# Vision-tower layer with attention and routed experts: the embedding computed one tile ahead, front loads in order of use, shared-expert units interleaved with the last attention tiles, routing cut into pieces

### Which function is being tuned?

```python
h = einsum('bnp,dp->bnd', patches, W) + b                 # 768 -> 256
h = concatenate([cls_tok, h], axis=1)                     # 37 tokens per image
# attention on x = layernorm(h), 4 heads of 64
q, k, v = split(x @ Wq.T), split(x @ Wk.T), split(x @ Wv.T)
attn = softmax(where(causal, q @ k.T, min)) @ v
sq = elu(q) + 1.0
A_mem = (sq @ mem) / (sq @ z + 1e-6)
g = sigmoid(betas)
h = h + (g * A_mem + (1 - g) * attn) @ Wo.T + bo
# feed-forward on x = layernorm(h)
shared = silu(x @ shared_w1.T) @ shared_w2.T              # 256 -> 1024 -> 256
top_k_gates, top_k_idx = top_k(x @ gate_w.T, 2)
gates = softmax(top_k_gates)
selected = sum over the 2 experts e of gates[e] * (silu(x @ experts_w1[e].T) @ experts_w2[e].T)
h = h + shared + selected
```

### What was edited?

- Front loads: patches of tile 0, embedding weights, their bias, patches of tile 1, then identity, projection weights, output bias, patches of tile 2; each group has a semaphore of its own.
- The embedding of tile s+1 is issued in step s, and all but tile 0 go to bank 1. The output bias is added into `h` in place.
- Weight chunks: 13 in the front part (before 16), 9 among the shared units, 14 among the slot tiles (two in each of the first seven).
- The pipelined front ends after step 11; the rest of attention is written out, with halves of shared units 0 to 3 between its pieces. The shared units' high halves of the hidden layer move from DVE to ACT, and their down projection accumulates three 256-column products in one place, so that one DVE instruction evicts it.
- Routing is cut into pieces between the halves of units 3 to 7; `fill_values` runs on DVE instead of GpSimd.
- The last slot step issues two down chunks after each of its first four up chunks, and DVE evicts tile 24 before it splits the hidden layer of tile 25.

```diff
-        FRONT_CHUNKS = EARLY * CHUNKS
         STEPS = NT + 5
 
-        STEP_CHUNKS = [0, 1, 2] + [1] * (NT - 2) + [2, 1, 1, 0]
-        assert sum(STEP_CHUNKS) == FRONT_CHUNKS and len(STEP_CHUNKS) == STEPS
+        STEP_CHUNKS = [0, 0, 0, 1, 1, 2, 2, 2, 2, 2, 1]
+        STEP_CHUNKS += [0] * (STEPS - len(STEP_CHUNKS))
+        FRONT_CHUNKS = sum(STEP_CHUNKS)
+        assert FRONT_CHUNKS <= EARLY * CHUNKS
...
-        LATE_SHARED = [0] + [1] * (UNITS - 1)
-        LATE_SLOT = [2, 2, 2, 2, 2, 1, 0]
+        LATE_SHARED = [0, 0, 0, 0, 1, 1, 1, 2, 2, 2]
+        LATE_SLOT = [2, 2, 2, 2, 2, 2, 2]
         LATE_COUNTS = LATE_SHARED + LATE_SLOT
         assert FRONT_CHUNKS + sum(LATE_COUNTS) == NCHUNK
...
+        def embed_bank(t):
+            return bank[1][0:T, D:2 * D] if t else bank[4][0:T, 0:D]
+
...
+        def rows_bank(t):
+            return bank[3] if t < NT - 3 else bank[0]
+
+        def up_bank(n, half_):
+            return 1 + 4 * half_ if n < UNITS else 2 * (n % 2) + half_
+
+        def down_bank(n):
+            if n >= UNITS:
+                return 5 + n % 2
+            return 6 if n >= 5 and n % 2 else 2
...
-            for dst, src in ((s_eb[0:T], embed_bias), (s_id, ident),
-                             (s_wqk.rearrange("p a b c -> p (a b c)"), w_qk),
-                             (s_wv.rearrange("p a b -> p (a b)"), w_v), (s_ob[0:T], out_bias)):
-                sp.dma_start(dst, src).then_inc(consts_in, 16)
+            sp.dma_start(s_eb[0:T], embed_bias).then_inc(bias_in, 16)
             load_patches(1)
+            sp.dma_start(s_id, ident).then_inc(ident_in, 16)
+            sp.dma_start(s_wqk.rearrange("p a b c -> p (a b c)"), w_qk).then_inc(project_in, 16)
+            sp.dma_start(s_wv.rearrange("p a b -> p (a b)"), w_v).then_inc(project_in, 16)
+            sp.dma_start(s_ob[0:T], out_bias).then_inc(out_bias_in, 16)
+            load_patches(2)
...
-                if step + 2 < NT:
-                    load_patches(step + 2)
+                if step + 3 < NT:
+                    load_patches(step + 3)
...
+                pe.wait_ge(h_ready, min(t + 2, NT))
...
-                if t >= 5:
-                    pe.wait_ge(h2_ready, t - 4)
-                if t >= 1:
-                    pe.wait_ge(h_ready, t)
+                if t >= 2:
+                    pe.wait_ge(xln_t_ready, t - 1)
                 for k in range(PC):
-                    mm = nc.tensor.matmul(bank[4][0:T, 0:D], s_patch[:, t % 2, k], s_we[:, k],
+                    mm = nc.tensor.matmul(embed_bank(t), s_patch[:, t % 2, k], s_we[:, k],
...
+            def shared_down(n, half_):
+
+                m = tokens_of(n)
+                pe.wait_ge(lo_ready, 2 * n + half_ + 1)
+                if half_ == 0:
+                    if n == 0:
+                        pe.wait_ge(prob_t_ready, NT)
+                    elif n < 5:
+                        pe.wait_ge(y_scaled, n)
+                    elif n == 5:
+                        pe.wait_ge(top_done, NT)
+                        pe.wait_ge(v_copied, NT)
+                    else:
+                        pe.wait_ge(y_scaled, n - 1)
+                for c in range(4 * half_, 4 * half_ + 4):
+                    at = 2 * KC * CHUNK + c * 2 * D
+                    for hid, w in ((hid_hi, 0), (hid_hi, 1), (hid_lo, 0)):
+                        mm = nc.tensor.matmul(bank[down_bank(n)][0:m, 0:D], hid[:, n % 2, c * P:c * P + m],
+                                              weights[:, at + w * D:at + (w + 1) * D],
+                                              start=(c == 0 and hid is hid_hi and w == 0),
+                                              stop=(c == HC - 1 and hid is hid_lo))
+                if half_:
+                    mm.then_inc(y_ready, 1)
...
+            for s in range(NT + 1):
+                if 0 <= s - 3:
                     turn_prob(s - 3)
-                if 0 <= s - 1 < NT:
+                if 0 <= s - 1:
                     turn_xln(s - 1)
-                if s < NT:
-                    embed(s)
-                if 0 <= s - 4 < NT:
+                if 0 <= s - 4:
                     turn_attn(s - 4)
-                if 0 <= s - 2 < NT:
+                if 0 <= s - 2:
                     scores(s - 2)
-                if 0 <= s - 1 < NT:
+                if s == 0:
+                    embed(0)
+                if s + 1 < NT and s != 1:
+                    embed(s + 1)
+                if 0 <= s - 1:
                     project(s - 1)
-                if s == NT + 1:
-                    project_out(s - 4)
-                if 0 <= s - 3 < NT:
+                if s == 1:
+                    embed(s + 1)
+                if 0 <= s - 3:
                     mix_values(s - 3)
                 if s < NT and 0 <= s - 5:
                     turn_rows(s - 5)
-                if 0 <= s - 4 < NT and s != NT + 1:
+                if 0 <= s - 4:
                     project_out(s - 4)
-                if s == STEPS - 2:
-                    pe.wait_ge(attn_ready, NT)
-                    wait_split(pe, CHUNKS)
-                    shared_up(0)
-                if s >= NT and s - 5 < NT:
+                if s == NT:
...
+            turn_prob(NT - 2)
+            turn_attn(NT - 3)
+            scores(NT - 1)
+            project_out(NT - 3)
+            shared_up(0, 0)
+            shared_up(0, 1)
+            turn_prob(NT - 1)
+            mix_values(NT - 2)
+            turn_rows(NT - 4)
+            shared_up(1, 0)
+            logits(NT - 4)
+            shared_up(1, 1)
+            turn_attn(NT - 2)
+            mix_values(NT - 1)
+            project_out(NT - 2)
+            shared_down(0, 0)
+            turn_attn(NT - 1)
+            shared_down(0, 1)
+            project_out(NT - 1)
+            turn_rows(NT - 3)
+            shared_up(2, 0)
+            logits(NT - 3)
+            shared_up(2, 1)
+            turn_rows(NT - 2)
+            shared_down(1, 0)
+            shared_down(1, 1)
+            turn_rows(NT - 1)
+            logits(NT - 2)
+            shared_up(3, 0)
+            logits(NT - 1)
+            shared_up(3, 1)
+            for n in range(4, UNITS):
+                shared_down(n - 2, 0)
+                shared_down(n - 2, 1)
+                if n == 8:
+                    inverse()
+                shared_up(n, 0)
+                if n == 4:
                     ranks()
-                if n < UNITS - 1:
-                    down(n - 1, (n - 1) % 2, tokens_of(n - 1), 0)
-                if n == 5:
-                    inverse()
+                shared_up(n, 1)
...
+            shared_down(UNITS - 2, 0)
             rows_of(0)
-            down(UNITS - 2, (UNITS - 2) % 2, tokens_of(UNITS - 2), 0)
+            shared_down(UNITS - 2, 1)
             pe.wait_ge(experts_known, 1)
             know(0)
             know(1)
             wait_split(pe, 2 * CHUNKS)
             slot_up(0, base_of[0])
             rows_of(1)
-            down(UNITS - 1, (UNITS - 1) % 2, tokens_of(UNITS - 1), 0)
+            shared_down(UNITS - 1, 0)
+            shared_down(UNITS - 1, 1)
+            pe.wait_ge(y_scaled, UNITS - 1)
...
-            for j in range(1, SLOT_TILES):
+            def last_slot(j):
+
+                this_expert, last_expert = base_of[j], base_of[j - 1]
+                n, b = UNITS + j, j % 2
+                pe.wait_ge(x_t_ready, j + 1)
+                for c in range(HC):
+                    up_chunk(n, b, P, this_expert, c)
+                    if c < HC // 2:
+                        down_chunk(n - 1, 1 - b, P, last_expert, 2 * c)
+                        down_chunk(n - 1, 1 - b, P, last_expert, 2 * c + 1)
+
+            for j in range(1, SLOT_TILES - 1):
                 slot_step(j)
+            last_slot(SLOT_TILES - 1)
             down(UNITS + SLOT_TILES - 1, (SLOT_TILES - 1) % 2, P, base_of[SLOT_TILES - 1])
...
+            def shared_hi(n, half_):
+
+                m = tokens_of(n)
+                act.wait_ge(hid_acted, 2 * n + half_ + 1)
+                if n >= 2 and half_ == 0:
+                    act.wait_ge(y_ready, n - 1)
+                src = act_out[:, half_].rearrange("p (a b) -> p a b", b=P)[:, :, 0:m]
+                dst = hid_hi[:, n % 2, half_ * 512:half_ * 512 + 512].rearrange("p (a b) -> p a b", b=P)[:, :, 0:m]
+                nc.scalar.mul(dst, src, H_SCALE).then_inc(hi_ready, 1)
...
                     copy_xln_t(s - 1)
+                if 0 <= s - 4:
+                    copy_attn_t(s - 4)
+                for c in chunks_at(s):
+                    split_hi(c)
+                if 0 <= s - 2:
+                    exps(s - 2)
                 if s < NT and 0 <= s - 5:
                     norm2(s - 5)
-                if 0 <= s - 4 < NT:
-                    copy_attn_t(s - 4)
-                if 0 <= s - 2 < NT:
-                    exps(s - 2)
-                if 0 <= s - 1 < NT:
+                if s < NT:
+                    norm1(s)
...
+                if s == NT:
```

(286 more changed lines are left out.)

127 lines of the change are left out of this document (42 added, 85 removed).

### What did one profiled run look like?

One profiled execution on the slowest core, in us unless ns is written; L12 is line 12 of the kernel. 1 busy time (PEld: TensorE's weight loads), 2 busy tenths in 40 slices (PEclk: granted clock), 3 DMA queues, 4 the chain that ended last, 5 costly groups with the idle time before them and its releaser, 6 DMA issues.

```text
span 371.5 us, 9355 instructions
## 1 busy us (share of the span) xinstructions
PE 325.2 (88%) x3278; PEld 265.6 (71%) x3278; DVE 244.5 (66%) x552; ACT 160.4 (43%) x359; POOL 160.6 (43%) x232
## 2 busy tenths in 40 slices
PE   3489989999999776689799999999999999999950
PEld 2367878787788575668588887777787777788730
DVE  0128878777877757789998779974654655555540
ACT  1136557765658764333323556633323323333300
POOL 0234456577565226006817124555445345344221
PEclk9789999999999859699999999999999999999995
DMA  7554323433222400645367657333232232332221
GB/s 256 152 190 159 97 86 118 119 117 113 78 82 83 137 24 28 209 164 131 83 116 205 152 147 199 58 58 44 45 58 41 50 58 34 54 52 38 30 28 14
DMA packets 18322, 36.33 MB, mean 98 GB/s; under 512 B 3269, under 2 KB 10920, under 8 KB 18280
## 3 DMA queue, kind: packets, MB, share of 16 engines
q1 hardware_dynamic: 11848, 27.71, 23.4%
q0 software_dynamic: 6432, 8.03, 14.6%
HBM read 28.52 MB, written 7.21 MB: 96 GB/s over the span
## 4 chain that ended last, share of the span: by engine, by line
PE 57%; DVE 16%; POOL 7%; ACT 7%; issue 6%; DMA 3%; SPq 1%; DVEq 0%; ACTq 0%; POOLq 0%
PE bank L654 18%; PE bank L667 12%; PE bank L669 6%; PE bank L525 5%; PE bank L436 3%; POOL weights L887 3%; ACT weights L701 3%; PE bank L474 2%; PE bank L607 2%; DMA weights<-in_out_bias 2%; DVE weights L1096 2%; PE bank L514 2%; DVE weights L994 2%; DVE hid_lo L1090 2%; POOL weights L889 1%
## 5 line engine op out<-in xcount | busy, mean ns | idle before, releaser
L654 PEld LDWEIGHTS bank<-x_t,weights 128*128 x1200 | 84.3, 98 | 26.0
L654 PE MATMUL bank<-x_t,weights 128*128 128x128 f16 x1200 | 99.8, 219 | 0.0
L791 ACT ACTIVATE act_out<-bank 128x512 f32<-128x512 f32 (+2 forms) x72 | 42.3, 588 | 117.4 <-PE bank L654 81.5
L667 PE MATMUL bank<-weights,hid_hi 128*128 x200 | 76.3, 382 | 0.0
L969 POOL DMA_INDIRECT out_rows<-y,add_id x26 | 42.4, 1629 | 73.8 <-DVE y L1261 64.7
L1088 DVE TENSOR_SCALAR hid_hi<-act_out 128x512 f16<-128x512 f32 (+2 forms) x72 | 31.2, 433 | 51.0 <-ACT act_out L791 50.9
L669 PE MATMUL bank<-weights,hid_lo 128*128 x200 | 54.5, 273 | 0.0
L1090 DVE SCALAR_TENSOR_TENSOR hid_lo<-act_out,hid_hi 128x512 f16<-128x512 f32 (+2 forms) x72 | 50.1, 696 | 2.5
L1096 DVE SCALAR_TENSOR_TENSOR weights<-stage,weights 128x1024 f16<-128x1024 f32 x36 | 43.6, 1226 | 4.6 <-ACT weights L755 4.5
L436 PE MATMUL bank<-weights 128*111 128x256 f32 x132 | 35.3, 423 | 8.5 <-DMA weights<-in_w_embed 5.7
L755 ACT ACTIVATE weights<-stage 128x1024 f16<-128x1024 f32 x36 | 37.0, 1046 | 0.0
(11 more groups left out here) (133 smaller groups left out, 518.4 us busy)
## 6 DMA issues: line engine op xcount, KB each, us to landing
stage<-in_w_ffn SPq DMA_DIRECT2D x36, 512.0 KB, 4.5
weights<-in_patches SPq DMA_DIRECT2D x11, 333.0 KB, 3.0
x_rows<-rows SPq DMA_DIRECT2D x11, 111.0 KB
out_rows<-weights SPq DMA_DIRECT2D x10, 111.0 KB
out_rows<-y POOLq DMA_DIRECT2D x9, 119.0 KB, 3.5
weights<-in_w_embed SPq DMA_DIRECT2D x1, 768.0 KB, 4.5
weights<-in_w_qk SPq DMA_DIRECT2D x1, 512.0 KB
slot_rows<-x_rows,gather_id POOLq DMA_INDIRECT x26, 3.6
```

What stands on the lines that cost most here:

```text
L654: mm = nc.tensor.matmul(o, weights[:, bass.ds(base + 2 * k * CHUNK + 2 * (col - col % D) + w * D + col % D, P)], x_t[:, b, (2 * x + k) * P ...
L667: nc.tensor.matmul(bank[5 + b][0:m, :], hid_hi[:, b, c * P:c * P + m], weights[:, bass.ds(at, 2 * D)], start=(c == 0), stop=False)
L791: nc.scalar.activation(d_, s_, ACT.Silu, scale=1.0 / (X_SCALE * W_SCALE)).then_inc(hid_acted, 1)
```

### What were the times without the change?

| | before |
|---|---|
| median of 3 | 374.34 us (372.99 to 374.45) |
| profiled execution | 373.42 us, its span 371.5 us |
| PE busy | 325.2 us (88%) |
| PEld busy | 265.6 us (71%) |
| DVE busy | 244.5 us (66%) |
| ACT busy | 160.4 us (43%) |
| POOL busy | 160.6 us (43%) |
| mean granted TensorE clock | 0.95 of 2.4 GHz |

### Did it help?

The kernel now needs 4.3% less time.

The changed kernel takes 357.1 us (median of 4, 356.52 to 359.86) against 373.66 us for the kernel before in the same comparison: ratio 0.957, 95% interval 0.952 to 0.963. It is 16.6 us faster, where 23.5 us were forecast (351 us), and lies inside the forecast range.

A forecast was written before the change was run, and what follows sets the result against it. TensorE was taken to bound most of the kernel, leaving its idle time, low-clock time and the program's ends to win: 7 + 2 + 15 + 3 - 3.5 = 23.5 us, so about 351 us, range 343 to 361.

The forecast's parts named there:

- The join: Last attention tiles and shared units, 120 to 200 us: shared halves fill idle time and low clock, DVE is relieved; 15 us.
- The head: Program start: loads in order and an embedding ahead take the 8.05 us load and 4.82 us embedding off the path; about 7 us.
- The steady front: Pipelined front, TensorE busy for 96.58 of 104 us: earlier exponentials and embeddings give only about 2 us more.
- The wait ahead of slot step 7: Slot tiles: all 36 chunks wanted, last two split after tile 5's eviction; TensorE stalls about 3.5 us, a loss.
- The end: Last slot tiles: tile 24's eviction ahead of tile 25's split lets the last addition come earlier; about 3 us.
- slow case: Joined orders: TensorE, ACT, DVE wait mutually, 2.5 us at each of 20 halves; about 378 us; over 0.5% slower, chance 0.03.

### Why the direction was right and the gain a third smaller

The main cause of the gain is the join of the shared expert's first units with the last attention tiles. Undone alone, with all else of the change kept, it cost 14.5 us: 371.64 us against 357.1 (13.5 us when each is set against the kernel before in its own comparison). So about 14 of the 16.6 us hang on it. The last attention tiles are a chain of small operations on DVE, ACT and GpSimd between TensorE's pieces. In the kernel before TensorE was busy there for only 27.28 of 38 us and its granted clock fell to 0.73 on average, between the two levels of 2.4 and 1.2 GHz; with shared halves in the gaps it is busy for 35.92 of 40 us and the clock stays at 1.00. With attention first it was busy for 29.24 of the same 40 us at 0.75. That is 6.7 us more idle time, and an estimated 7.3 us at the low clock (a quarter of 29.24), together 14.0 us. TensorE's waits from 104 to 150 us, first with attention first, then in the changed kernel (time in all, times, longest):

```profile
PE bank L471 <- DVE rows L1182: 4.2, 3, 2.2
PE bank L529 <- ACT x_t L826: 3.0, 4, 1.1
...
```

```profile
PE bank L529 <- ACT x_t L826: 1.8, 2, 1.1
PE bank L435 <- DVE weights L1178: 1.5, 2, 0.8
PE bank L471 <- DVE rows L1194: 1.2, 2, 0.7
...
```

Term by term, against the sum 7 + 2 + 15 + 3 - 3.5:

1. **The join (15 us forecast): undersized.** From attention's tile 6 to the first slot tile the changed kernel gained 22.8 us. The forecast had seen 22 us of idle time and low clock there and left 7 of them to the chains of small operations. The join alone is 14.2 us of the 22.8 at that place; the high halves of the hidden layer on ACT are 3.2 us (3.4 to 4.6 us in the total); the remaining 5 to 6 us were not taken apart by a run: the single eviction, the routing in pieces and the embedding one tile ahead were not undone alone. A likely part is the last steps of attention, which no longer hold an embedding: with attention first and the shared units after, the last tile's combine (where DVE joins the memory values and the attention output) still came 5.4 us earlier than before (134.42 against 139.81).

2. **The head (7 us forecast) was wrong.** It took the chain's 8.05 us of loading as a wait to be removed. The row was real, but it ran beside the first embedding, which started at 5.71 us when its own weights came and ended at 10.84; the eviction came at 11.44. With the loads in order and nothing else, the eviction came 1.2 us earlier, 0.7 of them because the first embedding itself ended earlier in that execution, and the kernel took 0.3% less. The embedding of 4.82 us between the first two normalisations was likewise only moved: TensorE must still do it. In the changed kernel it runs in the wait for the first normalisation, and the first combine of attention comes 1.3 us earlier, not 7; it came as early with the loads in order and nothing else (40.92 us, changed kernel 40.96). So nothing shows a gain of the embedding ahead at the start. That it comes back at the end of the pipeline, where a step is short of it, fits the 5.4 us of the last combine, and was not run alone.

3. **The steady front (2 us forecast) was 0, and less.** The lead of 1.3 us at tile 0 was gone at tile 6 (104.24 against 104.27 us), and was lost at once: from the combine of tile 0 to that of tile 1 the kernel before took 8.19 us, the changed one 9.84, and no run shows why. The new order shortens a later step from 10.83 to 9.8 us; but five steps now split two weight chunks instead of one and took 10.69 us. With one chunk in each step tile 6's combine came at 99.82 us. In the steps with two chunks, the chain goes through DVE's two chunk splits and the attention combine to TensorE's transposition of the result, here one step of the changed kernel:

```profile
80.05 1.28 DVE weights L1228 x2
81.33 0.91 issue
...
82.87 0.43 DVE weights L1169
83.29 0.34 DVE weights L1176
...
83.66 0.44 DVE weights L1178
...
84.14 0.41 PE bank L435 x2
```

   But the five chunks had to be split somewhere. Among the shared units three of them stood ahead of the routing tables and held up the first gather, TensorE waited for it for 3.9 us and ran at the low clock after it, 7.8 us in all were lost there, and the kernel took 360.74 us. A chunk moved is paid where it lands.

4. **The wait ahead of slot step 7 (3.5 us forecast): it came, and was twice that size.** All 36 chunks are demanded there, and the last two are split after tile 5's eviction. TensorE stood idle for 4.8 us, since DVE also had the second hidden half of tile 6 ahead of the eviction, and then ran at the low clock (granted clock 0.50 from 231 to 236 us): its groups of six took 0.64 us instead of 0.34. Together 7.0 us, measured by taking the late chunks away: the stretch from slot tile 6 to 7 fell from 12.76 to 5.74 us. The Trainium skill, page "TensorE: Matmul & The Clock Gate", section "HAM oscillation — how this bites in real kernels", describes this as a wait that makes the following work start at the low rate, beyond the idle time itself; this trace agrees, with 4.8 us idle and 2.2 us after it. The kernel as a whole gained only 3.6 us by that removal (353.51 us; 4.6 us by the ratios to the kernel before), as 2.4 us came back as a late first gather.

5. **The end (3 us forecast): 0.6 us against the kernel before, counted from the second activation of slot tile 24 to the end of the span.** The forecast took the last addition to come earlier by as much as the eviction, and it did not. Tile 24's eviction did come 2.7 us earlier beside tile 23's. But each addition to the output waits for the one before it to land and starts about 4.5 us after it (337.22, 341.77, 346.21), and the addition of tile 23 had not moved against that activation; the last addition came 0.9 us earlier against it. With the end as before in the changed kernel the trace showed 1.3 us more, and the time did not differ (357.58 us). The Trainium skill, page "DMA: Bandwidth & Descriptors", section "Rules for kernel authors", says why a kernel keeps such additions in line: an accumulating DMA reads its destination and writes it later, so what another access writes to the same bytes in between is lost, and the kernel must wait for the earlier DMA's semaphore. The trace shows that wait (3.00 and 2.90 us of GpSimd's idle time end at the DMA before); what happens without it was not run.

In sum, measured in the traces: 0 for head and steady front, 22.8 for the stretch of the join, 0.7 lost within slot tile 3 (the lead fell from 22.3 to 21.6 us between its two activations), 0.5 in slot tile 0, 7.0 lost ahead of slot step 7, and about 1.4 won over the rest of the slot tiles and the end, 16 us. The forecast's 351 us was 6 us off, while four of its five terms were off by a factor of two or more: 9 us too much at the front, 8 too little at the join, 3.5 too little for the stall and over 2 too much at the end. That the total came within the range is in part luck, since the errors of front and join cancelled.

The forecast's slow case was added up wrong: 2.5 us lost at each of 20 halves are 50 us, which gives about 401 us and not 378. It did not come: TensorE was busy for all 45 us of the shared units.

### What carries over to other kernels?

- Fill the draining tail of a software pipeline with independent work of the next stage: with attention first TensorE was idle for 10.8 of 40 us at a mean clock of 0.75, with shared halves in the gaps for 4.1 us at 1.00, and no other part of the change that was undone alone was worth a third as much.
- A transfer on the chain of waits that runs beside another operation is worth only the time by which it ends later, here 11.44 less 10.84 us and not 8.05, and an operation done one tile ahead is still paid. Price each by when its consumer's other inputs are ready.
- When work is spread by a table of counts, hold it against the place of its last consumer: two of 36 weight chunks, 2.36 us of DVE, cost 7.0 us because TensorE waited for them; and two chunks more among the shared units delayed the tables in front of the first gather by 2.2 us.

### What was not expected of the hardware?

- An idle time of 4.8 us in the midst of dense matmuls brought the clock down for about 5 us: six matmuls of 128 columns took 0.64 us from 232.88 to 236.1 us and 0.33 us after, so the stall cost nearly half as much again as its idle time.
- The first embedding, 12 float32 matmuls of 256 columns, took 5.13 us in one execution and 4.49 in another of the same instructions, with a granted clock of 1.00 in both. The 0.64 us between them are as much as the load order could win at that place (11.44 less 10.84 us). Why was not settled.
- With five chunks fewer in the front, a pipeline that had TensorE busy for 91% rose to 94% (88.32 of 94 us) and the kernel still took 360.74 us, as TensorE waited for gathers to land for 4.2 us instead of 0.4.
